# Token normalisation ahead of the second attention: statistics moved into the expert loop, two normalisations written as one

**Trace summary.** The page is one execution under the profiler, slowest core; times in us unless marked ns, Lnnn a source line. Parts: engine busy times, 40 slices in busy tenths (PEclk is TensorE's granted clock), DMA queues, the critical chain, the costliest instruction groups (busy, mean ns, idle before and its releaser), DMA issues. The chain is left out here.

```text
span 2859.8 us, 76443 instructions
## 1 busy us (share of the span) xinstructions
PE 2539.4 (89%) x29976; PEld 1423.5 (50%) x29976; DVE 2020.3 (71%) x6412; ACT 1432.3 (50%) x2087; POOL 1319.8 (46%) x1001
## 2 busy tenths in 40 slices
PE   4579999999997838999999999999999999995598
PEld 3433333333344824565555555655555556663365
DVE  4468888888865758776777777777776777753655
ACT  2247777777765024654545446455455455453122
POOL 2000000000002026786887877878878778885100
PEclk8679999999998958999999999999999999997799
DMA  5521111111101032212121222121312221211000
GB/s 152 156 88 25 24 25 23 26 23 26 23 7 30 1 98 57 51 41 65 38 68 38 51 55 51 38 68 30 76 37 52 51 52 41 49 29 52 1 0 15
DMA packets 145817, 131.00 MB, mean 46 GB/s; under 512 B 51571, under 2 KB 121531, under 8 KB 144960
## 3 DMA queue, kind: packets, MB, share of 16 engines
q1 hardware_dynamic: 145472, 126.23, 17.7%
HBM read 51.89 MB, written 13.43 MB: 23 GB/s over the span
## 5 line engine op out<-in xcount | busy, mean ns | idle before, releaser
L1576 ACT ACTIVATE a_probs<-psS 128x1024 f32<-128x1024 f32 (+1 forms) x448 | 432.5, 965 | 469.4 <-PE psS L1457 463.7
L645 ACT ACTIVATE a_probs<-psS 128x1024 f32<-128x1024 f32 (+2 forms) x512 | 443.9, 867 | 206.8 <-PE psS L586 206.5
L1902 POOL TENSOR_TENSOR a_acc<-a_acc,a_probs 128x512 f32<-128x512 f32 x320 | 406.9, 1271 | 180.2 <-ACT a_probs L1576 171.8
L1480 PE MATMUL psX<-a_probs,a_values 128*64 128x256 f32 x3328 | 463.8, 397 | 0.0
L672 DVE CUSTOM_DVE_ANT_0 a_junk<-psT,a_mask 128x384 f16<-128x384 f32 (+1 forms) x683 | 378.3, 573 | 61.5 <-PE psT L562 41.9
L1457 PE MATMUL psS<-a_both 64*128 64x256 f16 x4992 | 401.4, 275 | 21.9 <-ACT a_probs L1576 21.2
L1904 POOL TENSOR_TENSOR a_acc<-a_acc,a_probs 128x512 f32<-128x512 f32 x320 | 407.0, 1272 | 25.1
L989 POOL MEMSET r_ones<- 128x128 f16 x1 | 0.2, 205 | 694.5 <-POOLq L719 694.5
L1457 PEld LDWEIGHTS psS<-a_both 64*128 64x128 f16 x4992 | 218.6, 95 | 137.1 <-issue 67.0
L1480 PEld LDWEIGHTS psX<-a_probs,a_values 128*64 128x64 f32 x3328 | 201.6, 138 | 145.6 <-issue 72.6
L1741 DVE CUSTOM_DVE_ANT_0 a_junk<-psS,a_mask 128x400 f16<-128x400 f32 (+1 forms) x413 | 226.2, 571 | 49.7 <-PE psT L1434 25.1
(11 more groups left out here) (396 smaller groups left out, 5200.5 us busy)
## 6 DMA issues: line engine op xcount, KB each, us to landing
a_both<-xn SPq DMA_DIRECT2D x256, 132.0 KB, 2.4
a_both<-a_made_late SPq DMA_DIRECT2D x256, 100.1 KB, 2.3
a_kd<-p_kst SPq DMA_DIRECT2D x24, 416.0 KB, 3.4
a_keys<-a_kd SPq DMA_DIRECT2D x96, 75.0 KB
p_ctx<-in_ctx SPq DMA_DIRECT2D x8, 768.0 KB
a_ctx<-in_ctx SPq DMA_DIRECT2D x8, 768.0 KB
a_queries<-a_lowest SPq DMA_DIRECT2D x256, 0.5 KB, 2.0
a_wq<-in_wq SPq DMA_DIRECT2D x32, 128.0 KB, 2.3
```

The costliest lines, as they stand in the source:

```text
L645: nc.scalar.activation(dst, src, ACT.Exp).then_inc(exp_done, 1)
L1480: ins = nc.tensor.matmul(w.sums[64 * hd:64 * hd + 64, :], w.values[:, n % 2, c, 64 * hd:64 * hd + 64], w.probs[:, k % RING1, 2 * hd + x, : ...
L1576: nc.scalar.activation(dst, src, ACT.Exp).then_inc(exp_done, 1)
L1902: nc.gpsimd.tensor_tensor(acc, acc, src[:, :, 0, :], ALU.add).then_inc(sum_step, 1)
```

**Old kernel.**

| | us |
|---|---|
| time, median of 3 runs (lowest to highest) | 2861.78 (2856.48 to 2863.78) |
| the profiled execution's own time | 2861.61 |
| its span in the profile | 2859.8 |
| PE, DVE, ACT busy in the span | 2539.4, 2020.3, 1432.3 |
| PE busy from 940.0 to 990.4 us (the experts' last units) | 50.40 of 50.40 |
| PE, DVE, ACT busy from 990.4 to 1011.5 us (the normalisations) | 0.11, 19.08, 1.72 of 21.10 |
| PE, DVE, ACT busy from 1011.5 to 1035.0 us (the attention's start) | 7.46, 8.51, 5.33 of 23.50 |

**Computes.**

```python
def _layernorm(x, axis=-1, eps=1e-05):
    m = jnp.mean(x, axis=axis, keepdims=True)
    v = jnp.var(x, axis=axis, keepdims=True)
    return (x - m) / jnp.sqrt(v + eps)
...
x = x + jnp.tanh(g_xattn[0]) * _L0_xattn_ref(_layernorm(x, axis=-1), ctx_1024, ...)
x = x + jnp.tanh(g_ffn[0]) * _L0_ffn_ref(_layernorm(x, axis=-1), L0_ffn_Wg, L0_ffn_W1, L0_ffn_W2)
x = x + jnp.tanh(g_xattn[1]) * _L1_xattn_ref(_layernorm(x, axis=-1), ctx_1024, ...)
x = x + jnp.tanh(g_ffn[1]) * _L1_ffn_ref(_layernorm(x, axis=-1), ...)
...
def _L1_xattn_ref(query_sequences, key_sequences, value_sequences, ..., ln_g, ln_b, Wq, ...):
    q_in = _layer_norm(query_sequences, ln_g, ln_b)   # (x - mu) * rsqrt(var + eps) * g + b
    k_in = _layer_norm(key_sequences, ln_g, ln_b)
```

**Change tried.** block_experts0: in the last expert's turn VectorE computes, after the second, third and fourth unit, the statistics of the four tiles of the unit before, and those of the last four tiles after the loop. block_norm1: one square root of v (1 + eps) + eps^2, one reciprocal, and one pass from m.x to m.xn, tiles 0 to 7 on VectorE and 8 to 15 on ScalarE, which needs -mean / deviation as its bias. The later normalisation ahead of the second experts counts its semaphore from 2 instead of 4.

```diff
--- before.py
+++ after.py
@@ -837,7 +837,7 @@
     exp_done, counts, counted, steps, ready = (s.sem(f"e0_{n}") for n in ("exp", "counts", "counted", "steps", "ready"))
     w1_scaled, w1_high, w1_split, x_high, x_split = (
         s.sem(f"e0_{n}") for n in ("w1_scaled", "w1_high", "w1_split", "x_high", "x_split"))
-    w1_loaded = s.sem("e0_w1_loaded")
+    w1_loaded, measured = s.sem("e0_w1_loaded"), s.sem("e0_measured")
     loaded, wg_loaded, xt_last = s.sem("e0_loaded"), s.sem("e0_wg_loaded"), s.sem("e0_xt_last")
     hidden, gelu_done, out_full, added = (s.sem(f"e0_{n}") for n in ("hidden", "gelu_done", "out_full", "added"))
     count_after = {FIRST_COUNT + COUNT_EVERY * r: r for r in range(ROUNDS0)}
@@ -1063,6 +1063,16 @@
                 step(nc.vector.tensor_tensor(flag[:, :, :], flag[:, :, :], over_e(top[:, :]), ALU.is_equal))
                 step(nc.vector.scalar_tensor_tensor(m.gate[:, :, :], flag[:, :, :], m.gates[:, 1:2], probs[:, :, :],
                                                     ALU.mult, ALU.mult))
+                def statistics(blk):
+                    dve.wait_ge(added, UNITS0 - TOK // BANK + blk + 1)
+                    for k in range(blk * KB, blk * KB + KB):
+                        ins = nc.vector.bn_stats(m.stats[:, k, :], m.x[:, k, :])
+                    ins.then_inc(measured, 1)
+                    dve.wait_ge(measured, 2 * blk + 1)
+                    for k in range(blk * KB, blk * KB + KB):
+                        ins = nc.vector.bn_aggr(m.mv[:, k, :], m.stats[:, k, :])
+                    ins.then_inc(measured, 1)
+
                 for n in range(UNITS0):
                     e, blk = unit(n)
                     dve.wait_ge(out_full, n + 1)
@@ -1073,7 +1083,11 @@
                             m.x[:, blk * KB + k, :], down_banks[n % RING][:, k * P:(k + 1) * P],
                             m.gate[:, blk * KB + k, e:e + 1], m.x[:, blk * KB + k, :], ALU.mult, ALU.add)
                     ins.then_inc(added, 1)
+                    if e == X0 - 1 and blk > 0:
+                        statistics(blk - 1)
                 dve.wait_ge(added, UNITS0)
+                statistics(TOK // BANK - 1)
+                dve.wait_ge(measured, 2 * TOK // BANK)
 
 
 PAIRS1 = B * H // 2
@@ -1219,16 +1233,29 @@
 
 def block_norm1(nc, m, s):
 
+    stepped, rooted, scaled = s.sem("n1_stepped"), s.sem("n1_rooted"), s.sem("n1_scaled")
     with nc.Block() as block:
         @block.scalar
         def _(act):
-            ln_scalar(nc, act, m, s, 2)
-            ln_scalar(nc, act, m, s, 3)
+            act.wait_ge(stepped, 1)
+            nc.scalar.activation(m.rstd[:, 0:NT], m.var[:, 0:NT], ACT.Sqrt).then_inc(rooted, 1)
+            act.wait_ge(scaled, 2)
+            for k in range(NT // 2, NT):
+                nc.scalar.activation(m.xn[:, k, :], m.x[:, k, :], ACT.Identity, bias=m.var[:, k:k + 1],
+                                     scale=m.rstd[:, k:k + 1])
 
         @block.vector
         def _(dve):
-            ln_vector(nc, dve, m, s, m.x, m.xn, 2)
-            ln_vector(nc, dve, m, s, m.xn, m.xn, 3)
+            nc.vector.tensor_scalar(m.var[:, 0:NT], m.mv[:, 0:NT, 1], 1.0 + EPS, EPS * EPS, ALU.mult,
+                                    ALU.add).then_inc(stepped, 1)
+            dve.wait_ge(rooted, 1)
+            nc.vector.reciprocal(m.rstd[:, 0:NT], m.rstd[:, 0:NT]).then_inc(scaled, 1)
+            dve.wait_ge(scaled, 1)
+            nc.vector.scalar_tensor_tensor(m.var[:, 0:NT], m.mv[:, 0:NT, 0], -1.0, m.rstd[:, 0:NT], ALU.mult,
+                                           ALU.mult).then_inc(scaled, 1)
+            for k in range(NT // 2):
+                nc.vector.tensor_scalar(m.xn[:, k, :], m.x[:, k, :], m.mv[:, k, 0:1], m.rstd[:, k:k + 1],
+                                        ALU.subtract, ALU.mult)
 
 
 def attention1(nc, m, s, dram, w):
@@ -1966,7 +1993,7 @@
 
             @block.scalar
             def _(act):
-                ln_scalar(nc, act, m, s, 4)
+                ln_scalar(nc, act, m, s, 2)
                 act.wait_ge(turned, 1)
                 nc.scalar.copy(m.xT[:, 0:TOK // 2], m.psS[:, 0:TOK // 2]).then_inc(xt_act, 1)
                 act.wait_ge(logits_done, 1)
@@ -1976,7 +2003,7 @@
 
             @block.vector
             def _(dve):
-                ln_vector(nc, dve, m, s, m.x, m.xn, 4)
+                ln_vector(nc, dve, m, s, m.x, m.xn, 2)
                 nc.vector.memset(total[:, :], 0.0).then_inc(normed, 1)
                 dve.wait_ge(turned, 2)
                 nc.vector.tensor_copy(m.xT[:, TOK // 2:TOK], m.psS[:, TOK // 2:TOK]).then_inc(xt_dve, 1)
```

**Estimate beforehand.** VectorE, working alone between the last expert's additions and the second attention, was taken to set the end; the attention would begin near 1001.4 us instead of 1011.46, 10 us earlier, giving 2851.8 us, between 2843 and 2860.

**Outcome.** The kernel needs nearly the same time, 0.38% less.

The kernel after takes 2846.69 us (median of 20 runs, 2839.09 to 2855.3), the kernel before, run beside it, 2857.39 us (20 runs, 2852.13 to 2863.78). The ratio is 0.9962, 95% interval 0.9953 to 0.9971: 10.7 us less. A second set of runs of the same kernel, 12 beside 23 of before, gave 0.9981, interval 0.9968 to 0.9995. The two intervals overlap only between 0.9968 and 0.9971, and the runs of one kernel scatter by 9 to 20 us, so the time alone says "0.2 to 0.4% faster". The trace says it much more sharply, because it can measure the changed stretch by itself.

What follows compares the result with a forecast made beforehand.

Steps and rivals of the forecast that it cites:

- VectorE falls behind TensorE in the last expert's turn: Last expert's turn: four tiles' statistics, some 1.2 us, exceed VectorE's 0.66 us wait before each unit; work ends at 995.2 us.
- the table load becomes bare: Normalisation's block: ScalarE's 1.28 us table load, before hidden behind the statistics, now stands uncovered, to 997.0 us.
- ScalarE's eight tiles end last: Shared normalisation pass: ScalarE's eight tiles take 3.2 us against 2.1 us for VectorE's eight, ending at 1000.9 us.
- half of 4.19: Normalisation tiles: halving VectorE's tiles gives half of 4.19 us; rival for the kernel without sharing, 17.8 us to first transfer.
- The leaving of the normalisation's block: Between ScalarE's last tile, 1000.9 us, and the attention's begin near 1001.4 us: another 0.5 us.
- the whole rest moves forward: From the second attention on: transfers are issued only behind the normalisation, so the saving, 10 us, should move everything after.
- The way to the other side: Attention: TensorE granted one hundredth less clock over about 1,500 us costs 15 us, giving 2866.8 us; chance of slower 0.06.

**Why the prediction was right.**

It forecast 10 us less, and 10.7 us were measured in the first set of 20 runs each; the trace shows 10.61 us at the attention's first transfer and 10.26 us at the first work that waits for the loads. The second set of runs gave a smaller gain, 0.19%, some 5 us, with an interval from 0.05 to 0.32%. So the mechanism is confirmed by the stretch; that the first set's median difference came within 1 us of the forecast is partly luck. The time itself, 2846.69 us, lies 5.1 us under the forecast of 2851.8 us, mostly because the forecast started from 2861.78 us, the kernel before in three runs, which took 2857.39 us in twenty.

The main cause is the second normalisation pass that is gone. With the two normalisations written as one and nothing else changed, the stretch from the last expert's first unit to the attention's first transfer fell from 26.27 to 16.64 us, 9.63 of the 10.61 us, and the time could not be told from that of the whole change (ratios 0.9979 and 0.998 to before, and 0.9962 and 0.9981 for the whole change). The pass cost its whole length because VectorE worked alone in that stretch and the loads of the attention, for which ScalarE's first work there (gain and shift on the normalised tokens) waits last, were issued only when the normalisation's block had ended. The runs show this too: with those loads issued in the normalisation's block and both passes kept, the gain and shift began 28.37 us after the start of the last expert's first unit instead of 37.63 us, 9.26 us earlier, and the kernel took 0.9976 of the time before (0.9962 to 0.999). Most of what the change brought could thus also be had by moving the loads.

Point by point:

- That VectorE falls behind TensorE in the last expert's turn, where the statistics were put: right. Four tiles' statistics took 1.19 us there (988.13 to 989.32 us) against 0.66 us of waiting, and the idle time before the additions vanished. The last statistics ended at 994.98 us, forecast 995.2.
- That the table load becomes bare: right, and it is where the rest of the early statistics' gain went. Of the 4.43 us that the statistics took behind the experts, VectorE's lag in the last expert's turn cost 3.19 us. The instruction that makes the variance began 1.23 us earlier (10.23 us after the start of the last expert's first unit instead of 11.46), but the root waited for the table and began only 0.19 us earlier. With only the statistics moved, the kernel took 1.0006 of the time before (0.9991 to 1.002). With the table loaded during the experts and the tiles split 10 and 6, the stretch became 13.97 us instead of 15.66.
- What the Trainium skill says of this load (ScalarE: Activation LUTs, section What ACT_TABLE_LOAD costs) is about 1,283 ns for the load and a drain of some 1,380 ns more, 2.66 us for a switch. The trace agrees with the first, 1.28 us, and shows no second part: ScalarE had been idle for 61.53 us, and the root followed 1.29 us after the load's start. Nor does it where ScalarE had worked until just before: in the attention a copy ended at 1136.15 us, the load began at 1136.17 us and the next activation at 1137.46 us.
- That ScalarE's eight tiles end last: right, 3.18 us against a forecast of 3.2, and VectorE's 2.13 against 2.1. The sharing was worth 0.80 us of the stretch (16.46 us without it, 15.66 with it), not half of 4.19.
- The leaving of the normalisation's block was put at 0.5 us and took 0.25 us (1000.71 to 1000.96); this is 0.25 of the 0.44 us to the forecast of 1001.4 us.
- That the whole rest moves forward: right to the attention's first exponential (9.90 us earlier, counted from the start of the last expert's first unit) and to the block behind the attention (9.34 us earlier). What is lost on the way, 0.7 and 1.3 us of the 10.61, is no more than what two traces of one kernel differ by there (up to 1.03 us at the first; 0.49, 1.39 and 12.31 us at the second). So these traces neither show nor exclude that a microsecond is lost there.
- The way to the other side, a TensorE clock one hundredth lower over the attention, did not come: from the attention's first exponential to the block behind it both profiled executions had a granted clock of 0.97. But the scatter goes with the clock that an execution is granted on average: two executions of the kernel with one shared normalisation, statistics behind the experts and early loads, at mean clocks of 0.941 and 0.936, differed by 11.28 us in the attention.

What stays open: why two sets of runs of the same kernels differ as they do (0.9962 and 0.9981). The changed stretch repeated within 0.02 us in the two traces, so the difference lies in the rest of the kernel; which part of it was not settled, and that the clock causes the scatter was only read beside it, not tested. The kernel after ran at a mean clock of 0.9372 in the first set and 0.9356 in the second; at the 2.2 us per 0.001 that its 20 runs show, an estimate of 3.5 of the 6.1 us between its two medians goes with the clock. The clocks of the kernel before in the first set are not on record.

**What to carry to other kernels.**

Two normalisations in a row are one, with the variance v (1 + eps) + eps^2; on a stretch where one engine works alone and the next loads wait for its end, such algebra is worth its whole length (here 9.63 us), while moving part of the work under another engine is worth only what that turn has room for and the next wait leaves: of 4.43 us of statistics 3.19 us came back as VectorE's lag, a table load that came to light took 1.04 us, and 0.18 us were left. Before work is moved into an earlier block, look at what waits for that block's end: with the loads issued beside one shared normalisation, the early statistics cost 3.1 us (21.68 against 18.60 us to the gain and shift). For a gain of 0.2 to 0.4%, count a stretch in the trace from a common mark; the shortest one here repeated within 0.02 us where whole times scattered by 9 to 20 us.

**What the runs showed of the hardware.**

- In the kernel after a ScalarE instruction with scale and bias from memory took 477 ns for a tile of 128 x 128 (the median), and eight of them 3.18 us, 0.40 us each in a row; VectorE's with two such operands took 0.27 us each in a row (2.13 us for eight). An even split was therefore uneven by 1.17 us, and 10 and 6 ended within 0.11 us. The Trainium skill (ScalarE: Activation LUTs, section What ACT_TABLE_LOAD costs) gives 186 ns + 0.833 ns per element and some 93 ns for each such operand, which makes an estimate of 479 ns. The trace agrees with 477 ns.
- From the attention's first transfer to the end of its wait for the small loads it took 11.2 to 11.7 us in the kernels that issue them behind the normalisation, whatever stood ahead (11.36 us before, 11.71 us after, 11.21 us with one normalisation alone). The change did not shorten it. Issued in the normalisation's block, the loads needed as long where the gain and shift waited for them, 11.5 us in the kernel after and 11.6 us with one shared normalisation and late statistics.
- TensorE's granted clock was 1.00 from 940.0 to 990.4 us, where TensorE was busy without a gap, and 0.50, the lower of its two levels, from 1011.5 to 1035.0 us, behind 21 us in which TensorE had only 0.11 us of work. With half of that idle time gone, the start of the attention from 1001 to 1035 us ran at 0.50 all the same:

```profile
940.00:988.00 48.00, 48.00 (x432) 48.00 (x431) 34.27 (x125) 0.00 (x0) 0.00 (x0) 1.00 0.01 2
988.00:1001.00 13.00, 2.62 (x24) 2.45 (x23) 9.50 (x52) 4.68 (x10) 0.03 (x1) 0.68 0.00 1
1001.00:1035.00 34.00, 11.59 (x48) 9.31 (x49) 8.51 (x36) 13.62 (x27) 11.48 (x9) 0.50 0.49 163
```

These are windows of the kernel after: stretch, its us, busy us (instructions) of PE, PEld, DVE, ACT and POOL, granted clock, DMA share, GB/s.
